# Mixer rows turned on VectorE and sent to DRAM by channels, instead of turned on TensorE by the recurrence

**Trace summary.** How to read it: one execution, slowest core, us unless ns; L and a number is a source line. 1 busy time by engine, 2 the same in 40 slices (tenths; PEclk the granted TensorE clock), 3 DMA queues, 4 the chain that set the end, 5 groups by cost and what they waited for, 6 DMA issues and landing times.

```text
span 1095.4 us, 17774 instructions
## 1 busy us (share of the span) xinstructions
PE 1040.9 (95%) x6784; PEld 911.9 (83%) x6784; DVE 710.6 (65%) x1217; ACT 576.1 (53%) x1189; POOL 343.6 (31%) x465
## 2 busy tenths in 40 slices
PE   5799999999999977999999999899999999999997
PEld 5688889898988966899999999788888888888886
DVE  5999989999998988676677678854341142233123
ACT  7968686776868664566556655663203312321320
POOL 1014324241432415343534353323313312321331
PEclk9999999999999998999999999999999999999999
DMA  7421221404132452401100110435012012001001
GB/s 269 142 91 51 104 98 55 141 11 150 44 110 77 151 166 76 183 1 39 39 25 16 39 39 24 128 110 212 1 48 68 1 39 77 1 13 65 1 1 58
DMA packets 41332, 81.18 MB, mean 74 GB/s; under 512 B 7200, under 2 KB 13216, under 8 KB 39200
## 3 DMA queue, kind: packets, MB, share of 16 engines
q1 hardware_dynamic: 41248, 80.05, 21.6%
HBM read 67.18 MB, written 12.85 MB: 73 GB/s over the span
## 4 chain that ended last, share of the span: by engine, by line
PE 65%; DVE 18%; ACT 7%; issue 4%; POOL 3%; DMA 2%; SPq 0%; DVEq 0%; POOLq 0%; ACTq 0%
PE banks L1859 21%; PE banks L810 17%; PE banks L1872 11%; PE banks L1507 7%; DVE a_L L674 4%; PE banks L1475 4%; DVE c_gx L1366 1%; PE banks L926 1%; DVE c_cv L1342 1%; DVE a_xs L705 1%; DMA c_xb<-tokens 1%; PE banks L874 1%; DVE c_xb L1321 1%; ACT c_a L1241 1%; DVE a_ex L660 1%
## 5 line engine op out<-in xcount | busy, mean ns | idle before, releaser
L1759 ACT ACTIVATE d_sg<-banks,d_gs 128x512 f32<-128x512 f32 x64 | 44.0, 688 | 224.9 <-PE banks L1859 224.9
L1802 DVE SCALAR_TENSOR_TENSOR d_h<-banks,d_us,d_sg 128x512 f32<-128x512 f32 x64 | 48.0, 750 | 163.7 <-PE banks L1859 151.4
L1733 POOL TENSOR_TENSOR d_hl<-d_h,d_hh 128x512 fp32r<-128x512 f32 x64 | 83.4, 1303 | 158.1 <-ACT d_hh L1763 158.1
L1872 PE MATMUL banks<-d_wd,d_hh 128*128 128x512 f32 x256 | 101.1, 395 | 0.0
L1872 PE MATMUL banks<-d_wd,d_hl 128*128 128x512 f32 x256 | 100.9, 394 | 0.0
L649 DVE SCALAR_TENSOR_TENSOR a_xs<-a_xpre,a_cvec,a_xs 128x256 f32<-128x256 f32 x192 | 91.7, 543 | 1.0 <-ACT a_xs L454 1.0
L810 PE MATMUL banks<-a_xth,a_wxh 128*128 128x256 f32 x256 | 74.8, 292 | 2.7 <-DVE a_wxl L585 2.7
L674 DVE TENSOR_TENSOR_SCAN a_L<-a_L,a_ident 128x512 f32<-128x512 f32 x64 | 74.7, 1210 | 0.5
L810 PE MATMUL banks<-a_xth,a_wgh 128*128 128x256 f32 x256 | 74.6, 291 | 0.0
L341 POOL TENSOR_TENSOR a_sg<-a_sg 128x512 f32<-128x512 f32 x16 | 20.6, 1290 | 169.4 <-ACT a_sg L446 169.4
L810 PE MATMUL banks<-a_xtl,a_wxh 128*128 128x256 f32 x256 | 72.6, 284 | 0.0
(11 more groups left out here) (273 smaller groups left out, 3106.6 us busy)
## 6 DMA issues: line engine op xcount, KB each, us to landing
a_L<-decays SPq DMA_DIRECT2D x16, 1024.0 KB, 4.7
a_xf<-in_x_turned SPq DMA_DIRECT2D x16, 256.0 KB, 4.0
a_xr<-in_x SPq DMA_DIRECT2D x16, 256.0 KB, 2.8
tokens<-a_xr SPq DMA_DIRECT2D x16, 256.0 KB, 2.1
c_xb<-tokens SPq DMA_DIRECT2D x16, 256.0 KB, 3.1
d_xin<-tokens SPq DMA_DIRECT2D x16, 256.0 KB, 4.9
d_r<-tokens SPq DMA_DIRECT2D x16, 256.0 KB, 2.6
d_wd_codes<-in_down_w SPq DMA_DIRECT2D x4, 1024.0 KB, 9.4
```

The source lines that it names most:

```text
L1733: pool.tensor_tensor(hl[:, m, :], h32[:, m % 2, :], hh[:, m, :].bitcast(F32), ALU.subtract).then_inc(s_hl, 1)
L1759: act.activation(sg[:, m % 2, :], ps_g[:, m % 2, :], ACT.Silu, scale=gs[:, m:m + 1]).then_inc(s_sg, 1)
L1802: dve.scalar_tensor_tensor(out=h32[:, m % 2, :], in0=ps_u[:, m % 2, :], scalar=us[:, m:m + 1], in1=sg[:, m % 2, :], op0=ALU.mult, op1=ALU. ...
L1872: ins = pe.matmul(ps_o[:, c % 2, :], h[:, m, cols(c)], wd[:, m, :], start=(m == 0 and h is hh), stop=(m == M - 1 and h is hl))
```

**Old kernel.**

| | before |
|---|---|
| time, median of 3 runs | 1096.6 us (1095.79 to 1098.11) |
| profiled execution, its own time | 1097.13 us |
| span of its trace | 1095.4 us |
| TensorE (PE) busy | 1040.9 us, 95% |
| VectorE (DVE) busy | 710.6 us, 65% |
| ScalarE (ACT) busy | 576.1 us, 53% |
| GpSimd (POOL) busy | 343.6 us, 31% |
| DMA, mean of 16 engines on queue 1 | 21.6% of the span, 80.05 MB in 41,248 packets |

**Reference program.**

```python
def _layernorm(x, axis=-1, eps=1e-05):
    m = jnp.mean(x, axis=axis, keepdims=True)
    v = jnp.var(x, axis=axis, keepdims=True)
    return (x - m) / jnp.sqrt(v + eps)

def _L0_ffn_ref(x, weight, scale):
    ...
    out = jnp.einsum('bln,nk->blk', x, weight) * scale
    v_norm = jnp.maximum(jnp.linalg.norm(out, axis=-1, keepdims=True), EPS)
    scaled_norm = sqrt_c * v_norm
    out = out * (jnp.tanh(scaled_norm) / (scaled_norm + EPS))
    max_norm = MAX_NORM_RATIO / sqrt_c
    o_norm = jnp.maximum(jnp.linalg.norm(out, axis=-1, keepdims=True), EPS)
    out = out * jnp.minimum(max_norm / o_norm, 1.0)
    return out.astype(x.dtype)

def reference(...):
    x = L0_attn_hidden_states
    x = _layernorm(x + _L0_attn_ref(x, ...), axis=-1)   # the mixer
    x = _layernorm(x + _L0_ffn_ref(x, L0_ffn_weight, L0_ffn_scale), axis=-1)
    x = _layernorm(x + _L1_attn_ref(x, ...), axis=-1)   # the gated linear recurrence
    x = _layernorm(x + _L1_ffn_ref(x, ...), axis=-1)
    return x
```

**Patch.** In the mixer VectorE turns each chunk of normed rows in blocks of 32x32 (`turn_rows`) into a tile `a_blocks`, and SyncE sends each chunk in four transfers to a DRAM tensor that is laid out by channels (`store_turned`). The tile holds one chunk: `turn_rows(n)` waits until all chunks before it are sent, and the load of a residual into the rows' tile waits until they are turned. In the order of SyncE the decays of a step now come first, then the turned store of the rows of two steps before, then the residual's load, then the read-outs. In the recurrence SyncE loads the tokens by channels into `c_arrived`, and ScalarE and VectorE split them from there; TensorE's `turn_in` is gone.

```diff
...
@@ -166,6 +166,7 @@
...
     dt = sb("a_dt", [P, C, H], F32)
+    blocks = sb("a_blocks", [P, D], F32)
     by_head = slice(Z0, Z0 + H)
...
@@ -197,6 +198,7 @@
...
     s_op, s_res, s_var, s_std, s_done = (sem(n) for n in ("op", "res", "var", "std", "done"))
+    s_blocks, s_sent = sem("blocks"), sem("sent")
     s_dve, s_pool, s_act = sem("dve_order"), sem("pool_order"), sem("act_order")
...
@@ -252,12 +254,21 @@
...
                 wait(sp, s_st[j], 16 * s)
+                wait(sp, s_blocks, C * (s - 1) + j + 1)
                 sp.dma_start(xr[:, j, :], chunk(x_in, s, j)).then_inc(s_xr[j], 16)
...
                 sp.dma_start(chunk(x_out, s, j), xr[:, j, :]).then_inc(s_st[j], 16)
+
+        def store_turned(s):
+            by_channel = out_turned[s].rearrange("(q c) k t -> c k q t", q=4)
+            for j in range(C):
+                sp.wait_ge(s_blocks, C * s + j + 1)
+                for b in range(4):
+                    own = slice(j * P + 32 * b, j * P + 32 * b + 32)
+                    sp.dma_start(by_channel[:, :, :, own], blocks[32 * b:32 * b + 32].rearrange("c (k q t) -> c k q t", k=KD, q=4)).then_inc(s_sent, 16)
 
...
@@ -270,6 +281,8 @@
...
                                  da_d[s, :, g * HG + i, :].partition_broadcast(N)).then_inc(s_exd, 16)
+
+        def readouts(s):
             sp.wait_ge(s_cs, s + 1)
...
@@ -278,11 +291,14 @@
...
         for s in range(NS):
-            if s:
-                residual(s - 1)
             if s + 1 < NS:
...
             decays(s)
+            if s > 1:
+                store_turned(s - 2)
+            if s:
+                residual(s - 1)
+            readouts(s)
             if s == 0:
...
@@ -290,23 +306,30 @@
...
                     following_stage["load_x"](0)
+                    sp.wait_ge(s_yl, C * (NS - 1))
+                    sp.wait_ge(s_sq, C * (NS - 1))
+                    following_stage["load_turned"](0)
                     sp.wait_ge(s_xp, 4 * NS)
...
                 store(s - 1)
-        residual(NS - 1)
         sp.wait_ge(s_gate, 4 * NS)
         following_stage["constants"]()
+        store_turned(NS - 2)
+        residual(NS - 1)
         load_piece(NW + 2)
...
         following_stage["load_x"](1)
+        following_stage["load_turned"](1)
         sp.wait_ge(s_yp, R * C * NS)
...
         store(NS - 1)
+        store_turned(NS - 1)
         for j in range(C):
             sp.wait_ge(s_st[j], 16 * NS)
+        sp.wait_ge(s_sent, 64 * C * NS)
 
...
@@ -634,6 +657,11 @@
...
 
+        def turn_rows(n):
+            dve.wait_ge(s_done, n + 1)
+            wait(dve, s_sent, 64 * n)
+            dve.transpose(blocks, xr[:, n % C, :]).then_inc(s_blocks, 1)
+
         def conv_pair(s, p):
...
@@ -776,10 +804,14 @@
...
             gating(C * s)
+            if s:
+                turn_rows(C * s - 2)
             update(C * s + 1)
...
             low(C * s)
+            if s:
+                turn_rows(C * s - 1)
             if s + 1 < NS:
...
@@ -797,6 +829,8 @@
...
         normalize(C * NS - 1)
+        turn_rows(C * NS - 2)
+        turn_rows(C * NS - 1)
         low_piece(NW + 3)
...
@@ -955,8 +989,6 @@
...
             gate(s, 3)
-            if s + 1 == NS:
-                following_stage["turn_in"](0)
             state(C * s)
...
@@ -976,10 +1008,9 @@
...
         out_proj(C * NS - 1, 1)
-        following_stage["turn_in"](1)
 
     last = {"transposes": (s_xdt, 4 * NS), "projections": (s_sg, 4 * NS), "residual": (s_res, C * NS), "mean_sq": (s_rv, C * NS),
-            "gate": (s_gate, 4 * NS), "output": (s_op, C * NS), "low_output": (s_yl, C * (NS - 1)),
+            "gate": (s_gate, 4 * NS), "turned": s_sent, "output": (s_op, C * NS), "low_output": (s_yl, C * (NS - 1)),
             "again": {"small": Again(s_small, 64), "late": Again(s_L[0], 16 * NS), "down": Again(s_L[1], 16 * NS),
...
@@ -1015,6 +1046,7 @@
...
     bxh = sb_tokens("c_bxh", [P, KD, T], F32R)
+    arrived = Sbuf(nc, sb_tokens.at, SBUF_END)("c_arrived", [P, KD, T], F32)
     bxl = sb_tokens("c_bxl", [P, KD, T], F32R)
...
@@ -1058,7 +1090,8 @@
...
     s_st = [sem(f"st{j}") for j in range(C)]
-    s_bt, s_bh, s_bl, s_bm, s_ob, s_ssq, s_nm, s_th, s_f = (sem(n) for n in ("bt", "bh", "bl", "bm", "ob", "ssq", "nm", "th", "f"))
+    s_tokens = [sem(f"tokens{j}") for j in range(C)]
+    s_bh, s_bl, s_bm, s_ob, s_ssq, s_nm, s_th, s_f = (sem(n) for n in ("bh", "bl", "bm", "ob", "ssq", "nm", "th", "f"))
     s_bvar, s_bstd, s_bln = sem("bvar"), sem("bstd"), sem("bln")
...
@@ -1075,6 +1108,9 @@
...
 
+    def ks(j):
+        return slice(j * KD // C, (j + 1) * KD // C)
+
     def slot(s):
...
@@ -1091,6 +1127,12 @@
...
                 sp.dma_start(chunk(x_out, s, j), finished(s)[:, j, :]).then_inc(s_st[j], 16)
+
+        def load_turned(s):
+            wait(sp, s_bm, C * s)
+            sp.wait_ge(last["turned"], 64 * C * (s + 1))
+            for j in range(C):
+                sp.dma_start(arrived[:, ks(j), :], turned_in[s, :, ks(j), :]).then_inc(s_tokens[j], 16)
 
...
@@ -1103,6 +1145,7 @@
...
             for s in range(NS - 2):
+                load_turned(s + 2)
                 if s + SLOTS < NS:
...
@@ -1118,7 +1161,7 @@
...
 
-        return {"load_x": load_x, "constants": constants, "main": main}
+        return {"load_x": load_x, "load_turned": load_turned, "constants": constants, "main": main}
 
...
@@ -1193,11 +1236,9 @@
...
         def turn_in(s):
-            if s == 0:
-                act.wait_ge(*last["low_output"])
-            for j in range(C):
-                act.wait_ge(s_bt, C * s + j + 1)
-                act.activation(bxh[:, :, cols(j)], ps_t[:, j], ACT.Copy).then_inc(s_bh, 1)
+            for j in range(C):
+                act.wait_ge(s_tokens[j], 16 * s + 16)
+                act.activation(bxh[:, ks(j), :], arrived[:, ks(j), :], ACT.Copy).then_inc(s_bh, 1)
 
...
@@ -1303,7 +1344,7 @@
...
                 dve.wait_ge(s_bh, C * s + j + 1)
-                dve.tensor_tensor(bxl[:, :, cols(j)], ps_t[:, j], bxh[:, :, cols(j)].bitcast(F32), ALU.subtract).then_inc(s_bl, 1)
+                dve.tensor_tensor(bxl[:, ks(j), :], arrived[:, ks(j), :], bxh[:, ks(j), :].bitcast(F32), ALU.subtract).then_inc(s_bl, 1)
 
...
@@ -1457,17 +1498,6 @@
...
     def tensor(pe):
-        def turn_in(s):
-            for j in range(C):
-                pe.wait_ge(s_x[s % SLOTS][j], 16 * (s // SLOTS + 1))
-                if s:
-                    pe.wait_ge(s_xl, C * (s - 1) + j + 1)
-                else:
-                    pe.wait_ge(*last["transposes"])
-                for k in range(KD):
-                    done = pe.transpose(ps_t[:, j, k, :], slot(s)[:, j, k * P:(k + 1) * P], ident)
-                done.then_inc(s_bt, 1)
-
         def tokens(ps_x, xh, xl, w, j):
...
@@ -1480,15 +1510,18 @@
...
                 pe.wait_ge(*split["b"])
-            for j in range(C):
-                pe.wait_ge(s_bl, C * s + j + 1)
+            pe.wait_ge(s_bl, C * s + C)
+            for j in range(C):
                 wait(pe, s_res, C * (s - 3) + j + 1)
...
                 pe.wait_ge(s_bln, C * s + j + 1)
-                pe.wait_ge(s_bl, C * s + j + 1)
+                if s:
+                    pe.wait_ge(s_xl, C * (s - 1) + j + 1)
+                else:
+                    pe.wait_ge(*last["transposes"])
                 for k in range(KD):
...
@@ -1546,13 +1579,11 @@
...
                         between=None if s else lambda: turn(1))
-                if s + 2 < NS:
-                    turn_in(s + 2)
             for m in range(EARLY):
...
 
-        return {"turn_in": turn_in, "project": bounded, "turn": turn, "main": main}
+        return {"project": bounded, "turn": turn, "main": main}
 
...
```

More of the change, by code:

```diff
@@ L87, in inverse_root, with mamba2 @@
     return pool.tensor_tensor(out, v, powers[:, 1:2].broadcast_to(v.shape), ALU.pow)
-def mamba2(nc, signals, psum, ident, powers, x_in, x_turned, x_out, da_d, c_d, w_x, w_bc, w_gate, w_out, conv, head_terms, d_skip, norm_w, fill, space, following):
+def mamba2(nc, signals, psum, ident, powers, x_in, x_turned, x_out, out_turned, da_d, c_d, w_x, w_bc, w_gate, w_out, conv, head_terms, d_skip, norm_w, fill, space, following):
     T = 256
@@ L987, in mamba2, with bounded_rg_lru @@
     return (sync, gpsimd, scalar, vector, tensor), last, split, (scan_at, scan_end, sb.end, at_xf, at_xs)
-def bounded_rg_lru(nc, signals, psum, ident, powers, x_in, x_out, scale, vectors, b_out, W, split, last, spaces, room, ahead):
+def bounded_rg_lru(nc, signals, psum, ident, powers, x_in, turned_in, x_out, scale, vectors, b_out, W, split, last, spaces, room, ahead):
     T = 256
@@ L1909, in build @@
     decays = nc.dram_tensor("decays", [8, 2, 16, P], F32, kind="Internal").ap()
+    turned = nc.dram_tensor("turned_rows", [8, P, KD, 2 * P], F32, kind="Internal").ap()
     readouts = nc.dram_tensor("readouts", [8, 16, 2 * P], F32, kind="Internal").ap()
@@ L1927, in build @@
```

(4 more changed lines are left out.)

**Predicted.** The prediction took a chain of waits alternating between VectorE and TensorE, returning every 48.07 us, to bound the mixer. It summed 1096.6 + 72 + 5 - 8 = 1165.6 us and predicted 1165 us, between 1130 and 1195.

**Effect.** New time over old: 1.066, so slower.

| | before | after |
|---|---|---|
| time, median | 1097.4 us (1095.79 to 1099.38, 4 runs) | 1170.4 us (1169.13 to 1171.43, 4 runs) |
| ratio to before | 1 | 1.066, 95% interval 1.0647 to 1.0673 |
| span of the trace | 1095.4 us | 1168.8 us |
| first bounded product on TensorE | 394.5 us | 453.6 us |
| first projection of the recurrence (w_x) | 431.5 us | 491.5 us |

The change made the kernel slower by 73 us. The lower rows of the table say where: they are the times at which TensorE begins a stage, each read from the trace as the first start of that tile's matmuls. Up to the bounded product 59.1 us are lost (453.6 - 394.5), up to the first projection 0.9 more, from there to w_ag 8.2 more (27.8 against 19.6), in the recurrence 5.1 more (273.3 against 268.2), and behind it 0.1.

A forecast was written before the change was run, and what follows sets the result against it.

The forecast's parts named there:

- main step: Mixer: a step's second turn waits for the first block's store, issued behind the next step's decays; VectorE stands 9 to 15 us.
- the mixer's term: Mixer, steps 1 to 6: 12 us lost in each from the wait before the second turn, 72 us in all.
- the other two: Outside the mixer's steps: 5 us lost for the last two stores, and 8 us gained from transposes removed in the recurrence.
- The landing: Mixer: the first block's turned store reaches DRAM 4 to 10 us after its first issue, at 321 to 327.
- The border: End of the mixer: the last two turned stores add 5 us.
- The gain: Recurrence: 64 transposes of 272 ns leave TensorE, 17.4 us end to end; half counted as gained, 8 us.

**Why the range held, and which terms of the sum were wrong.**

The prediction was 1165 us, and the changed kernel takes 1170.4. Its main step was right, one of its terms was too large, one too small, and one had the wrong sign; the errors nearly cancelled. That the sum lies only 5 us from the measured time is in part luck: the mixer's term was 13 us too large, and the other two together were 17 us too small.

**The main cause: the wait on the one tile of turned rows, 59 of 73 us.** The prediction said that the second turn of a step would wait for the store of the first, which SyncE issues behind the next step's decays, and that the wait returns in each step. The trace shows VectorE idle for 9.68 us ahead of that turn, ended by the store, and a period of 57.52 us where it was 48.07. With the store of the first chunk moved ahead of the decays, the wait is gone and the kernel takes 1125.0 us; with the load of the first chunk's residual moved there too it takes 1111.3 us, the mixer's period is 48.01 us, and the recurrence's first product begins 0.5 us later than before the change. The same turns and the same stores are made in all three. So it is the place of two kinds of transfer in SyncE's order that cost the time in the mixer, and not the turning, nor the traffic of short pieces.

**Its size was too large.** The prediction took 12 us a step, 72 in all; the waits were 9.7 to 10.9 us and the stage lost 59. The landing was put at 4 to 10 us after the first of the four issues, an estimate that named no measured transfer; it came 4.4 us after it in the step shown (300.83 to 305.22), at the low end, as the last of the four stores, 64 KB in pieces of 128 bytes, landed 2.42 us after its own issue.
The Trainium skill, "DMA: Bandwidth & Descriptors", section "Why small descriptors are slow (HBM only)", says that each packet carries a fixed overhead. The trace can't tell such an overhead from the fixed part of a transfer: a store of 64 KB in short pieces lands after 2.4 us (median), one of 256 KB by rows after 2.2.

**The border was too small.** For the last two stores the prediction took 5 us. In the kernel with the first store moved (1125.0 us), leaving out the last step's turns and stores brings back 8.3 us. The last turn waits 5.44 us for its predecessor's store, and the load of the recurrence's bias `c_bo`, which SyncE issues only after the last turned store has landed, goes out at 506.36 us instead of 437.29, 69 us later, where the stage around it begins 60 later. The wait that ended last there is GpSimd's for this bias: 15.99 us where it was 7.37 before, and 6.32 with the last step's rows not sent. The last turn's wait lies ahead of that in the same row: the turn begins at 501.13, its stores are issued until 504.48, and the bias load follows. A kernel with only the bias load moved was not run.

**The gain had the wrong sign.** The prediction counted 8 us for 64 transposes taken from TensorE. With the recurrence's side of the change alone, its tokens loaded by channels from an input and no turned store made, the kernel lost 5.6 us. The step that failed is to price removed work by the engine it leaves. On the chain of waits before, from 451 to 719 us, the transposes stand only three times, four of them in 0.66 us each time, so some 2 us in all. Behind TensorE's projections that chain runs over ScalarE and VectorE: decay, split, square, scan. One such place of the chain before:

```profile
499.63 3.21 DMA c_xb<-tokens
...
502.89 0.66 PE banks L1468 x4
...
542.52 0.52 DVE c_bxl L1306
...
543.12 0.68 DVE c_bxl L1306
```

And of the chain after:

```profile
612.37 0.57 DVE c_bxl L1347
...
612.99 1.76 DVE c_bxl L1347
...
644.56 4.82 DMA c_arrived<-turned_rows
```

There the change made the split longer. TensorE stood 8.4 us for `c_bxl`, in six steps, where it had waited nowhere, and a step takes 37.2 us instead of 36.4 (by SyncE's loads of rows in four steps, 567.60 to 716.29 against 498.37 to 643.79).

The timelines after show the slow split in one step, VectorE's line and GpSimd's, and ahead of them VectorE's line of the first step, where GpSimd does nothing in that time.

```profile
449.96 1.27 DVE L1347 TENSOR_TENSOR c_bxl<-c_arrived,c_bxh 128x512 fp32r<-128x512 f32 x2
...
612.37 2.38 DVE L1347 TENSOR_TENSOR c_bxl<-c_arrived,c_bxh 128x512 fp32r<-128x512 f32 x2 [5.08 <-ACT c_bxh L1241]
...
611.23 2.97 POOL L1201 TENSOR_TENSOR c_xb<-c_xb,c_bo 128x512 f32<-128x512 f32 x2
```

Before, the pair of splits from PSUM beside the same GpSimd passes:

```profile
542.52 1.29 DVE L1306 TENSOR_TENSOR c_bxl<-banks,c_bxh 128x512 fp32r<-128x512 f32 x2 [5.66 <-ACT c_bxh L1200]
...
541.41 2.56 POOL L1158 TENSOR_TENSOR c_xb<-c_xb,c_bo 128x512 f32<-128x512 f32 x2
```

So neither reading both inputs from SBUF (1.27 us) nor GpSimd's passes beside an input in PSUM (1.29) makes the pair slow, but both together do (2.38); GpSimd's pair of passes grows from 2.56 to 2.97 us.
The Trainium skill, "SBUF — State Buffer", section "SBUF: two separate sides", says that a VectorE operation with two SBUF inputs and a GpSimd operation that reads SBUF exclude one another. These lines agree with it, in that both became longer where they meet and the split alone did not.

The split is not the only new part of that chain. Three times the chain after runs over the load of the rows by channels, which lands 4.4 to 4.8 us after its issue; before it ran three times over the load by rows, 3.2 to 3.3 us. How the loss of 5.6 us divides between split and load was not tried. The other new parts are ScalarE's copy, 632 ns from SBUF against 580 from PSUM, and a bounded product that waits for both halves of the split at once, since it is now cut by channels.

**What to carry to other kernels.**

A tile with one buffer ties its writer to the queue that empties it: before adding one, follow the store back through the issuing engine's order to the wait that it stands behind, and see whether the writer's own work releases that wait. If it does, the delay returns in every step, and it can be mended without a second buffer by moving the store ahead of that wait; here two transfers moved brought back 59 us. The same question holds for a load that a store is put ahead of, as the bias at the border shows. Work taken from a busy engine gains only where that engine's wait ended last; read the chain of the stage before counting it.

**What the runs showed of the hardware.**

- A 32x32 block turn of a 128x512 float32 tile on VectorE takes 0.70 us (697 to 714 ns in all runs), as much as an addition on a tile of that size, 0.69 us.
- Issuing a transfer on SyncE took 0.42 us (median) for `a_ex` and 0.63 us (median) for a turned store with 512 short pieces; 16 and 4 of them in a row made 7.43 and some 2.6 us that no engine shows as busy.
- Two subtractions on 128x512 tiles on VectorE took 1.29 us with one input in PSUM beside GpSimd's additions, 1.27 us with both inputs in SBUF while GpSimd stood still, and 2.38 us with both in SBUF beside these additions.
- TensorE's granted clock fell after the standstill. The rows of two stretches and of the mixer's main part in the changed kernel (busy us (x instructions) of PE, PEld, DVE, ACT, POOL, then the clock, the DMA share and GB/s):

```profile
305.00:310.00 5.00, 0.00 (x0) 0.00 (x0) 4.68 (x10) 2.70 (x3) 0.00 (x0) 0.78 0.29 53
310.00:315.00 5.00, 4.44 (x13) 3.62 (x14) 5.00 (x12) 4.31 (x10) 1.73 (x2) 0.50 0.43 118
50.00:390.00 340.00, 298.64 (x2346) 267.87 (x2344) 270.48 (x458) 215.88 (x527) 95.75 (x120) 0.92 0.26 80
```

TensorE stood for 5.92 us before 310.56, and then worked at 0.50, the lower of its two levels (1.2 of 2.4 GHz); from 318 on it is 1.00 again. Over the stretch the mean is 0.92; with the two transfers moved it is 0.99. In this step it cost at most 0.76 us, VectorE's wait for TensorE that is left there.
